# A two-layer language model tower on one core: the second attention's scores one tile sooner, memory columns in two parts, projections shared by four heads, and another order of gathers in the first attention

## The chip, the cores and the metric

The kernel runs on one core of one Trainium2 chip, in one launch. The time is the device time of that core in microseconds (us). The kernel before takes 2597.78 us, the median of three runs (2594.69 to 2600.97). A profiled execution is one more run with the hardware profiler on; every row of the profile below is of that one execution.

The engines are PE (TensorE, matrix products and transposes), PEld (its weight load), DVE (VectorE), ACT (ScalarE), POOL (GpSimd) and SP (SyncE, which here only issues DMAs). Each runs its own list of instructions in order, and they meet at semaphores.

## The reference, cut to what matters

```python
h = _L0_tok_ref(x, L0_tok_W)                     # 16 x 512 tokens, 64 features, gathered from a table
h = h + _L0_attn_ref(_layernorm(h, axis=-1), ...)
h = h + _L0_ffn_ref(_layernorm(h, axis=-1), ...) # routed by sample
h = h + _L1_attn_ref(_layernorm(h, axis=-1), ...)
h = h + _L1_ffn_ref(_layernorm(h, axis=-1), ...)

def _L1_attn_ref(x, ...):                        # b = 16 samples, n = 512, h = 8 heads, hd = 32, m = 4
    qkv = (x @ w_qkv + b_qkv).reshape(b, n, 3, h, hd).transpose(2, 0, 3, 1, 4)
    q, k, v = (qkv[0], qkv[1], qkv[2])
    k = jnp.concatenate([k, mem_k for every sample], axis=2)   # 512 + 4 columns
    v = jnp.concatenate([v, mem_v for every sample], axis=2)
    scores = jnp.einsum('bhnd,bhsd->bhns', q, k) * hd ** (-0.5) * scale
    scores = jnp.where(diag, neg, scores)        # a token doesn't see itself
    vk = jax.lax.top_k(scores, 32)[0][..., -1:]
    attn = jax.nn.softmax(jnp.where(scores < vk, neg, scores), axis=-1)
    out = jnp.einsum('bhns,bhsd->bhnd', attn, v)
    return out.transpose(0, 2, 1, 3).reshape(b, n, h * hd) @ w_proj + b_proj
```

For each of 16 samples, 8 heads and 512 queries the second attention keeps the 32 largest of 516 scores. That selection is what takes the time.

## The kernel before, in words

`tower` runs five phases with a barrier between them: `setup` (weights, the identity matrix, and the gathers of the first 16 token tiles), `attention0`, `router`, `experts`, and `attention1_ffn`, which takes over four fifths of the time. Nothing is scheduled by a planner: every engine's list is written out by hand.

**First attention.** It works on eight pairs of samples. A pair is 8 tiles of 128 tokens. POOL gathers a tile with one indirect DMA (L176 in setup, L281 in the phase), masks padding for a pair (`embed`, L289) and takes the inverse square root for the norm (L294, L296). DVE computes the mean and variance (L340, L343), normalises (`norm1`, L348, and `norm2`, the same line, for the second norm) and takes the maxima of the scores (L365). The mask, square roots and gathers of later pairs stand in one list on POOL.

**Second attention.** A tile is 128 queries of one head, so a head n has tiles j = 0 to 3 and a batch (one sample) has 32 tiles; there are 512. One tile goes through these steps:

1. PE multiplies queries by keys into one of two banks `ps_s` (`score`, L1047), ACT copies the 512 columns to `scores` (L1230). The four memory columns of all four tiles are copied by one ACT instruction (`copy_memory`, L1226).
2. POOL masks the diagonal (L1366) and adds the two halves of the row as integers (`both`, L1372).
3. DVE takes the greater of each pair of columns (`greater`, L1500). POOL subtracts it from the sum, which leaves the lesser (L1380).
4. DVE finds the 32 largest with ten further instructions (L1527 to L1541, the last of which signals `found`). Two tiles are interleaved, the odd one five steps behind. `greater` of a tile two further on stands at step 5 of each tile, right behind another tile's `found`.
5. POOL turns the largest and the 32nd value into factors (L1454), ACT makes the term that pushes dropped scores away (`drop`, L1235), POOL subtracts it (`masked`, L1461), ACT takes the exponential (L1240), PE transposes it (L1054), ACT copies it back (L1245) and PE multiplies by the values (`apply`, L1066).

What POOL, ACT and PE do between two signals `found` is called a slot here, and named by head and tile: slot (4, 1) begins when tile 1 of head 4 is found. In slot (h, j) POOL does L1454, L1380 (for the head after), L1461, and then L1366 and L1372 for tile j of head h + 1. Side work of the second feed-forward layer, for the batch before, is spread over the slots (`side`): on POOL, four additions to routed weights, four scalings of heads, and a chain of three small instructions at (4, 0); on ACT, four-part norms at (3, 1), (3, 3) and (4, 1), and layers at (5, 3) and (6, 1).

Queries and keys are projected per head: `project` (L1034) in slot (h, 3) makes queries and keys of head h + 2 in 64 rows of a bank, and ACT copies them to two tensors (`copy_qk`, L1206, L1207) at the end of the head. The tensors have 128 rows, of which 96 stay zero. SP loads the head's weights and the sample's features before each of them.

## Time and profile before

| | |
|---|---|
| median of three runs | 2597.78 us |
| profiled execution, device time | 2589.25 us |
| its span, first to last instruction | 2587.5 us |
| DVE busy | 2323.8 us, 90% |
| PE busy | 2080.9 us, 80% |
| POOL busy | 1936.2 us, 75% |
| ACT busy | 1800.6 us, 70% |
| mean granted TensorE clock | 0.952 |

The busy shares are of the whole span. An instruction's own duration and the idle time in front of it on its engine are told apart in the profile: "[1.23 <-POOL c_scores L1366]" says that the engine sat idle for 1.23 us until that instruction of POOL ended.

### The profile page before, as it was taken

Reading aid. Unit: us, or ns where it says so; the run is one execution under the profiler, and the core shown is the slowest. Engines: PE = TensorE matmul, PEld = TensorE weight load, DVE = VectorE, ACT = ScalarE, POOL = GpSimd, SP = SyncE. Lnnn points to the kernel's source line nnn. Section 1 sums busy time; section 2 is a strip of 40 time slices with the busy share of each in tenths; the row PEclk is TensorE's granted clock in tenths of the full one; section 3 lists DMA queues with packets and bytes.
Section 4 is the critical chain, followed back from the end, with each engine's and each line's share of the span. In section 5 each row is a group of like instructions: output and inputs, shape, how many; then the busy total and the mean of one; then the engine's idle time right before and its main releaser. Section 6 shows DMA issues by size and latency. Waiting matters only on the chain.

```text
span 2587.5 us, 47962 instructions
## 1 busy us (share of the span) xinstructions
PE 2080.9 (80%) x11402; PEld 1239.3 (48%) x11402; DVE 2323.8 (90%) x8692; ACT 1800.6 (70%) x3653; POOL 1936.2 (75%) x3018
## 2 busy tenths in 40 slices
PE   3673757888888888888888888888888888888885
PEld 1231324555555555555554555454555555555553
DVE  3662969999999999999999999999999999999993
ACT  2342327778787877777777777787877777877774
POOL 6721437888888888888888888888888888887883
PEclk9786879999999999999999999999999999999997
DMA  1000000000000000000000000000000000000000
GB/s 36 16 1 10 21 11 8 11 19 11 20 7 20 10 20 10 18 10 20 10 18 11 9 18 10 20 10 17 10 20 10 20 8 20 10 20 10 21 8 13
DMA packets 58339, 36.82 MB, mean 14 GB/s; under 512 B 37960, under 2 KB 48716, under 8 KB 58285
## 3 DMA queue, kind: packets, MB, share of 16 engines
q1 hardware_dynamic: 55363, 33.53, 5.6%
q0 software_dynamic: 2048, 2.10, 0.4%
q10 hardware_dynamic: 874, 0.58, 0.1%
q8 instruction: 21, 0.34, 0.1%
q14 instruction: 33, 0.27, 0.0%
HBM read 13.91 MB, written 2.10 MB: 6 GB/s over the span
## 4 chain that ended last, share of the span: by engine, by line
DVE 34%; PE 20%; POOL 11%; issue 9%; ACT 7%; SPq 3%; DMA 1%; POOLq 0%; DVEq 0%; ACTq 0%
DVE c_largest L1539 9%; DVE c_left L1537 8%; PE c_ps_o L1066 7%; PE c_ps_s L1047 6%; DVE c_greater L1500 4%; DVE c_left_lesser L1529 4%; POOL c_masked L1461 3%; DVE c_greater L1527 3%; DVE c_greater L1531 3%; DVE c_largest L1541 3%; POOL c_lesser L1380 2%; PE c_ps_t L1054 2%; ACT c_scores L1230 2%; SPq L989 1%; ACT c_expT L1245 1%
## 5 line engine op out<-in xcount | busy, mean ns | idle before, releaser
L1066 PE MATMUL c_ps_o<-c_expT,c_vals 128*33 128x128 f32 x5120 | 670.2, 279 | 239.4 <-ACT c_expT L1245 237.6
L1066 PEld LDWEIGHTS c_ps_o<-c_expT,c_vals 128*33 128x33 f32 x5120 | 528.4, 112 | 518.1 <-ACT c_expT L1245 492.8
L1461 POOL TENSOR_TENSOR c_masked<-c_scores,c_masked 128x516 f32<-128x516 f32 x512 | 655.7, 1281 | 140.0 <-ACT c_masked L1235 127.8
L1047 PE MATMUL c_ps_s<-c_kT,c_qT 128*128 128x512 f32 x1024 | 560.6, 631 | 51.3 <-ACT c_kT L1207 49.8
L1235 ACT ACTIVATE c_masked<-c_scores,c_shift 128x516 f32<-128x516 f32 x512 | 370.1, 723 | 305.6 <-POOL c_shift L1454 305.6
L1537 DVE MATCH_REPLACE8 c_left<-c_largest,c_left 128x274 f32<-128x274 f32 x1024 | 434.9, 425 | 0.0
L1539 DVE MAX8 c_largest<-c_left 128x8 f32<-128x274 f32 x1024 | 433.9, 424 | 0.0
L1380 POOL TENSOR_TENSOR c_lesser<-c_both,c_greater 128x258 int32<-128x258 int32 x512 | 375.1, 733 | 42.2 <-DVE c_greater L1500 2.8
L1240 ACT ACTIVATE c_masked<-c_masked,c_shift 128x516 f32<-128x516 f32 x512 | 370.5, 724 | 36.5 <-POOL c_masked L1461 36.3
L1372 POOL TENSOR_TENSOR c_both<-c_scores 128x258 int32<-128x258 int32 x512 | 360.7, 705 | 42.7
L1230 ACT ACTIVATE c_scores<-c_ps_s 128x512 f32<-128x512 f32 x512 | 300.9, 588 | 129.3 <-PE c_ps_s L1047 129.2
L1245 ACT ACTIVATE c_expT<-c_ps_t 128x640 f32<-128x640 f32 x512 | 357.0, 697 | 23.8 <-PE c_ps_t L1056 23.8
L1054 PE MATMUL c_ps_t<-ident,c_masked 128*128 128x128 f32 x2048 | 330.1, 284 | 9.2 <-ACT c_masked L1240 9.2
L1054 PEld LDWEIGHTS c_ps_t<-ident,c_masked 128*128 128x128 f32 x2048 | 226.8, 142 | 159.3 <-issue 137.4
L1500 DVE TENSOR_TENSOR c_greater<-c_scores 128x258 f32<-128x258 f32 x512 | 244.8, 478 | 60.9 <-POOL c_scores L1366 59.7
L1527 DVE MAX8 c_greater<-c_lesser 128x8 f32<-128x258 f32 x512 | 214.6, 419 | 9.2 <-issue 5.4
L1047 PEld LDWEIGHTS c_ps_s<-c_kT,c_qT 128*128 128x128 f32 x1024 | 158.9, 194 | 131.4 <-ACT c_kT L1207 74.4
L1541 DVE MAX8 c_largest<-c_left 128x8 f32<-128x274 f32 x512 | 221.1, 432 | 0.0
L1454 POOL TENSOR_TENSOR c_shift<-c_largest,c_factors 128x2 f32<-128x2 f32 x512 | 138.7, 271 | 106.3 <-DVE c_largest L1541 100.7
L1537 DVE MATCH_REPLACE8 c_left<-c_largest,c_greater 128x274 f32<-128x274 f32 x512 | 217.2, 424 | 0.0
L1539 DVE MAX8 c_largest<-c_greater 128x8 f32<-128x274 f32 x512 | 217.0, 424 | 0.0
L1531 DVE MAX8 c_greater<-c_left_lesser 128x8 f32<-128x258 f32 x512 | 213.1, 416 | 0.0
(188 smaller groups left out, 2802.5 us busy)
## 6 DMA issues: line engine op xcount, KB each, us to landing
c_x_in<-normedT SPq DMA_DIRECT2D x128, 128.0 KB
c_w_routed<-in_w_routed SPq DMA_DIRECT2D x64, 129.0 KB, 2.1
c_w_qk<-w_qk SPq DMA_DIRECT2D x128, 16.2 KB
c_vals<-mem_v SPq DMA_DIRECT2D x128, 0.5 KB
out<-c_result SPq DMA_DIRECT2D x16, 128.0 KB, 2.0
c_w_vm<-w_vm SPq DMA_DIRECT2D x64, 18.3 KB
e_w<-in_w_b SPq DMA_DIRECT2D x32, 32.5 KB, 1.9
hidden<-in_table,token_ids POOLq DMA_INDIRECT x64
```

What stands on the lines that cost most here:

```text
L1047: nc.tensor.matmul(ps_s[(u + j + 1) % 2][:, :], qT[u][:, j * P:(j + 1) * P], kT[u][:, :], start=True, stop=True).then_inc(s_ps, 1)
L1054: nc.tensor.transpose(ps_t[j % 2][:, c * P:(c + 1) * P], masked[j % 2][:, c * P:(c + 1) * P], t["ident"][:, :])
L1066: last = nc.tensor.matmul(ps_o[0:HV, j * P:(j + 1) * P], vals[u][:, c, :], expT[j % 2][:, c, :], start=(c == 0), stop=(c == T))
L1230: nc.scalar.activation(scores[u][:, j, 0:S], ps_s[(u + j + 1) % 2][:, :], ACT.Copy).then_inc(s_copied, 1)
L1235: nc.scalar.activation(masked[j % 2][:, :], scores[u][:, j, :], ACT.Relu, scale=-STEEP, bias=shift[:, j, 1:2]).then_inc(dropped, 1)
L1240: nc.scalar.activation(masked[j % 2][:, :], masked[j % 2][:, :], ACT.Exp, bias=shift[:, j, 0:1]) \
L1245: nc.scalar.activation(expT[j % 2][:, :, :], ps_t[j % 2][:, 0:(T + 1) * P].rearrange("p (c q) -> p c q", c=T + 1), ACT.Copy).then_inc(expT ...
L1372: nc.gpsimd.tensor_tensor(both[:, j, :], scores[u][:, j, 0:HALF].bitcast(I32), scores[u][:, j, HALF:SK].bitcast(I32), ALU.add).then_inc(su ...
L1380: nc.gpsimd.tensor_tensor(lesser[:, j, :].bitcast(I32), both[:, j, :], greater[:, j, 0:HALF].bitcast(I32), ALU.subtract).then_inc(lesser_r ...
L1461: nc.gpsimd.tensor_tensor(masked[j % 2][:, :], scores[u][:, j, :], masked[j % 2][:, :], ALU.subtract) \
L1537: link(lane, nc.vector.match_replace(left[lane][:, :], eight, source, REMOVED))
L1539: link(lane, nc.vector.max(eight, source))
```

## The change

**Second attention.** Scores, their copy, the diagonal mask and `both` are made one tile sooner: in slot (h, j) ACT and POOL now prepare tile j + 1 of head h + 1, and in slot (h, 3) tile 0 of head h + 2. PE makes a score in the slot before the one in which ACT copies it, but tile 0 in the same slot (h, 3). The memory columns are copied in two parts, tile 0 and tiles 1 to 3, since tile 0 now comes ahead. Four heads share one projection: two products over all 128 rows of a bank (queries of four heads, keys of four heads), in slots (2, 2) and (6, 2). Each head's queries are copied to a tensor of its own with zeros in the other heads' rows, four copies, and the keys of four heads with one copy. The copy of the values moved to slot 1, and SP loads only the features, twice a batch.

```diff
+            def project(b, c):
+                four = slice(c * 4 * HD, (c + 1) * 4 * HD)
+                pe.wait_ge(staged[c], b * 16 + 16)
+                pe.wait_ge(s_copied, (b * 2 + c) * FOUR - 1 + S_CREDIT)
+                nc.tensor.matmul(ps_s[0][:, :], t["w_q"][:, four], x_in[c][:, :], start=True, stop=True).then_inc(s_ps, 1)
+                pe.wait_ge(s_copied, (b * 2 + c) * FOUR + S_CREDIT)
+                nc.tensor.matmul(ps_s[1][:, :], t["w_k"][:, four], x_in[c][:, :], start=True, stop=True).then_inc(s_ps, 1)
...
                 first_batch, first = first, first and hh == 0
-                turns_ahead = None if last and hh >= H - 2 else turns + 1
-                last = last and hh == H - 1
-                if not last:
-                    score(n + 1, 1 - u, 0)
-                if not first:
-                    apply(n - 1, 1 - u, T - 1)
-                if not last:
-                    score(n + 1, 1 - u, 1)
...
+                for j in range(T):
+                    if j == 0:
+                        if not first:
+                            apply(n - 1, 1 - u, T - 1)
                         if not last:
-                            pe.wait_ge(memory_copied, n + 2)
-                        if not first:
-                            queries_first(n - 1).then_inc(v_ps, 1)
-                        else:
-                            pe.sem_inc(v_ps, 1)
-                    if turns_ahead is not None and j + 1 == T:
-                        project(n + 2, u, turns_ahead)
-                        if u == 0:
-                            pe.wait_ge(v_copied, n + 2)
-                            project_values()
-                    apply(n, u, j - 1, turns)
+                            score(b, hh + 1, 2)
+                    elif j == 1:
+                        if not last:
+                            score(b, hh + 1, 3)
+                            pe.wait_ge(memory_copied, (n + 2) * 2)
+                    elif j == 2 and u == 0 and two_more:
+                        if hh == 2:
+                            project(b, 1)
+                        elif hh == 6:
+                            project(b + 1, 0)
+                    elif j == 3 and two_more:
+                        score(b, hh + 2, 0)
+                    if j:
+                        apply(n, u, j - 1, turns)
+                    if j == 3 and two_more:
+                        score(b, hh + 2, 1)
                     turn_over(n, j)
+                    if j == 1 and not first:
+                        pe.wait_ge(outputs_copied, n)
+                        if not last:
+                            pe.wait_ge(vals_copied, n + 2)
+                        queries_first(n - 1).then_inc(v_ps, 1)
+                    elif j == 2 and u == 0 and two_more:
+                        pe.wait_ge(outputs_copied, n + 1)
+                        pe.wait_ge(vals_copied, n + 2)
+                        project_values((hh + 2) % H)
                     side(b, (hh, j), first_batch)
...
+            def copy_qk(b, c):
+                act.wait_ge(s_ps, (b * 2 + c) * FOUR + 1)
+                for i in range(4):
+                    ours = slice(i * HD, (i + 1) * HD)
+                    last = nc.scalar.activation(qT[i][ours, :], ps_s[0][ours, :], ACT.Copy)
+                last.then_inc(s_copied, 1)
+                act.wait_ge(s_ps, (b * 2 + c) * FOUR + 2)
+                nc.scalar.activation(kT[:, :], ps_s[1][:, :], ACT.Copy).then_inc(s_copied, 1)
...
+                n, u, pairs = b * H + hh, hh % 2, b * (H // 2) + 1
                 first_batch, first = first, first and hh == 0
-                ahead = not (last and hh >= H - 2)
-                last = last and hh == H - 1
+                two_more, last = not (last and hh >= H - 2), last and hh == H - 1
                 if not last:
-                    copy_memory(1 - u, pairs)
+                    copy_memory(1 - u, pairs + (hh + 1) // 2, slice(1, T))
                 for j in range(T):
                     drop(n, u, j)
-                    if not last:
-                        copy_scores(n + 1, 1 - u, j)
-                    if j == 1 and not first:
-                        copy_outputs(n - 1)
-                    if j == 2:
+                    if j + 1 < T and not last:
+                        copy_scores(b, hh + 1, j + 1)
+                    elif j + 1 == T and two_more:
...
-                    if not last:
-                        exclude_self(n + 1, 1 - u, j)
-                        add_halves(n + 1, 1 - u, j)
+                    if j + 1 < T and not last:
+                        exclude_self(b, hh + 1, j + 1)
+                        add_halves(n + 1, 1 - u, j + 1)
+                    elif j + 1 == T and two_more:
+                        exclude_self(b, hh + 2, 0)
+                        add_halves(n + 2, u, 0)
                     side(b, (hh, j), first)
```

**First attention.** Setup gathers 8 tiles in place of 16. On POOL the gathers of a pair are broken up, with the square roots ahead of most of them. The first pair runs its four maxima before the second pair's norm, and at the end the last pair's outputs are turned before the second norm of the pair ahead of it.

```diff
+                    pool.wait_ge(gathered[n % 4], (n + 3) // 4 * 16 * TILES)
...
+            for n in range(3):
+                gather(n + 1, range(2))
+                reciprocal_root(0, var1, rstd1, n)
+                gather(n + 1, range(2, TILES))
+                embed(n + 1)
+            gather(4, range(2))
+            for n in range(1, PAIRS):
+                if n + 2 < PAIRS:
+                    reciprocal_root(0, var1, rstd1, n + 2)
+                if n + 3 < PAIRS:
+                    gather(n + 3, range(2, 6))
+                reciprocal_root(1, var2, rstd2, n - 1)
+                if n + 3 < PAIRS:
+                    gather(n + 3, range(6, TILES))
+                    embed(n + 3)
                 if n >= 2:
                     save_normed(n - 2)
-                if n + 3 < PAIRS:
-                    embed(n + 3)
                 if n + 4 < PAIRS:
-                    gather(n + 4, range(T))
-                if n + 2 < PAIRS:
-                    reciprocal_root(0, var1, rstd1, n + 2)
-                if n + 4 < PAIRS:
-                    gather(n + 4, range(T, TILES))
-                if n:
-                    reciprocal_root(1, var2, rstd2, n - 1)
```

**How the rows of PE move.** These are PE's rows in the first batch, head 2, slots 2 and 3 (and before, the first row of head 3). `c_ps_s` is a bank of scores, `c_kT` and `c_qT` are keys and queries, `c_expT` and `c_masked` belong to the exponentials, `c_ps_v` to the values. Before:

```order
L1047 MATMUL c_ps_s1<-c_kT1,c_qT1 128x512
L1066 MATMUL c_ps_o<-c_expT1,c_vals0 33x128 x5
L1054 MATMUL c_ps_t<-ident,c_masked0 128x128 x4
L1056 MATMUL c_ps_t<-ident,c_masked0 4x128
L1034 MATMUL c_ps_s0<-c_x_in0,c_w_qk0 64x512
L1040 MATMUL c_ps_v<-c_w_vm,c_x_in0 128x72 x4
L1066 MATMUL c_ps_o<-c_expT0,c_vals0 33x128 x5
L1054 MATMUL c_ps_t<-ident,c_masked1 128x128 x4
L1056 MATMUL c_ps_t<-ident,c_masked1 4x128
L1047 MATMUL c_ps_s1<-c_kT0,c_qT0 128x512
```

And now, the same two slots:

```order
L1057 MATMUL c_ps_s0<-c_x_in1,w_q 128x512
L1059 MATMUL c_ps_s1<-c_x_in1,w_k 128x512
L1092 MATMUL c_ps_o<-c_expT1,c_vals0 33x128 x5
L1080 MATMUL c_ps_t<-ident,c_masked0 128x128 x4
L1082 MATMUL c_ps_t<-ident,c_masked0 4x128
L1065 MATMUL c_ps_v<-w_vm,c_x_in1 128x72 x4
L1073 MATMUL c_ps_s0<-c_kT,c_qT0 128x512
L1092 MATMUL c_ps_o<-c_expT0,c_vals0 33x128 x5
L1073 MATMUL c_ps_s1<-c_kT,c_qT0 128x512
L1080 MATMUL c_ps_t<-ident,c_masked1 128x128 x4
```

The projection moved from slot 3 into slot 2 and became two products; the values moved behind the transposes of slot 2; the first score of head 4 (the row with `c_qT0`) moved from head 3 into slot 3 of head 2, with a second one behind the next `apply`.

**How the rows of POOL move at the start of the first attention.** `DMA hidden` is a gather, `hidden<-hidden,a_not_pad` the mask, `a_rstd` the inverse square root. Before, behind the first two pairs' masks and roots, from the second to the fourth:

```order
L296 TENSOR_TENSOR a_rstd<-a_var_eps,minus_half 128x8
L281 DMA hidden<-in_table,token_ids 128x64 x8
L289 TENSOR_TENSOR hidden<-hidden,a_not_pad 128x512
L281 DMA hidden<-in_table,token_ids 128x64 x8
L289 TENSOR_TENSOR hidden<-hidden,a_not_pad 128x512
L281 DMA hidden<-in_table,token_ids 128x64 x4
L294 TENSOR_SCALAR a_var_eps<-a_mean_var 128x8
L296 TENSOR_TENSOR a_rstd<-a_var_eps,minus_half 128x8
L281 DMA hidden<-in_table,token_ids 128x64 x4
```

And now, behind the root of pair 0:

```order
L284 DMA hidden<-in_table,token_ids 128x64 x6
L292 TENSOR_TENSOR hidden<-hidden,a_not_pad 128x512
L284 DMA hidden<-in_table,token_ids 128x64 x2
L297 TENSOR_SCALAR a_var_eps<-a_mean_var 128x8
L299 TENSOR_TENSOR a_rstd<-a_var_eps,minus_half 128x8
L284 DMA hidden<-in_table,token_ids 128x64 x6
L292 TENSOR_TENSOR hidden<-hidden,a_not_pad 128x512
L284 DMA hidden<-in_table,token_ids 128x64 x2
L297 TENSOR_SCALAR a_var_eps<-a_mean_var 128x8
```

Before, the root of pair 2 stood behind 20 gathers of the phase; now it stands behind 18, of which 8 are pair 1's, and behind each mask stand two gathers and then a root.

## Rows read from the trace of the kernel before

**Rows 1.** The page: span, busy line, and four of its costliest groups

```profile
span 2587.5 us, 47962 instructions
PE 2080.9 (80%) x11402; PEld 1239.3 (48%) x11402; DVE 2323.8 (90%) x8692; ACT 1800.6 (70%) x3653; POOL 1936.2 (75%) x3018
L1461 POOL TENSOR_TENSOR c_masked<-c_scores,c_masked 128x516 f32<-128x516 f32 x512 | 655.7, 1281 | 140.0 <-ACT c_masked L1235 127.8
L1380 POOL TENSOR_TENSOR c_lesser<-c_both,c_greater 128x258 int32<-128x258 int32 x512 | 375.1, 733 | 42.2 <-DVE c_greater L1500 2.8
L1500 DVE TENSOR_TENSOR c_greater<-c_scores 128x258 f32<-128x258 f32 x512 | 244.8, 478 | 60.9 <-POOL c_scores L1366 59.7
```

**Rows 2.** Busy by stretch: length, each engine's busy us (x instructions), clock, DMA

```profile
378.40:2552.00 2173.60, 1848.82 (x10635) 1140.79 (x10633) 2104.56 (x7712) 1671.72 (x3353) 1774.04 (x2834) 0.99 0.06 14
```

**Rows 3.** DVE's waits from 400 us on: total us, times, longest us

```profile
DVE c_greater L1500 <- POOL c_scores L1366: 48.0, 56, 1.4
```

**Rows 4.** Line 1500 on DVE: ns min/median/max

```profile
L1500 DVE TENSOR_TENSOR c_greater<-c_scores x512: 396/427/831, 378.3 to 2532.4; 128x258 f32<-128x258 f32 x171
```

**Rows 5.** Timeline of POOL, 1537 to 1549: start us, us, line, [idle before]

```profile
1538.26 1.04 POOL L1431 TENSOR_TENSOR c_rstd<-c_var_eps,minus_half 128x4 f32<-128x4 f32 x1 [0.18 <-POOL c_var_eps L1427]
1539.48 0.20 POOL L1435 TENSOR_TENSOR c_shift_n<-c_neg_mean,c_rstd 128x4 f32<-128x4 f32 x1 [0.18 <-POOL c_rstd L1431]
1539.63 0.19 POOL L1454 TENSOR_TENSOR c_shift<-c_largest,c_factors 128x2 f32<-128x2 f32 x1
1540.66 1.27 POOL L1461 TENSOR_TENSOR c_masked<-c_scores,c_masked 128x516 f32<-128x516 f32 x1
1541.89 0.29 POOL L1366 TENSOR_SCALAR_AFFINE_SELECT c_scores<-c_scores 128x128 f32<-128x128 f32 x1
1542.27 0.88 POOL L1372 TENSOR_TENSOR c_both<-c_scores 128x258 int32<-128x258 int32 x1
```

**Rows 6.** Timeline of DVE, 1539 to 1550

```profile
1540.54 0.44 DVE L1541 MAX8 c_largest<-c_left 128x8 f32<-128x274 f32 x1
1542.21 0.43 DVE L1500 TENSOR_TENSOR c_greater<-c_scores 128x258 f32<-128x258 f32 x1 [1.23 <-POOL c_scores L1366]
```

**Rows 7.** Timeline of all engines, 1570 to 1574.5

```profile
1571.34 0.64 POOL L1372 TENSOR_TENSOR c_both<-c_scores 128x258 int32<-128x258 int32 x1
1571.44 0.82 DVE L1500 TENSOR_TENSOR c_greater<-c_scores 128x258 f32<-128x258 f32 x1
1571.94 0.38 POOL L1454 TENSOR_TENSOR c_shift<-c_largest,c_factors 128x2 f32<-128x2 f32 x1
```

**Rows 8.** Timeline of ACT, 1527 to 1545

```profile
1533.24 0.57 ACT L1206 ACTIVATE c_qT<-c_ps_s 32x512 f32<-32x512 f32 x1
1533.82 0.59 ACT L1207 ACTIVATE c_kT<-c_ps_s 32x512 f32<-32x512 f32 x1
1535.62 0.60 ACT L1230 ACTIVATE c_scores<-c_ps_s 128x512 f32<-128x512 f32 x1 [0.39 <-PE c_ps_s L1047]
```

**Rows 9.** Timeline of POOL, 0 to 110

```profile
3.48 1.21 POOL L176 DMA_INDIRECT hidden<-in_table,token_ids  x1 [2.02 <-DMA token_ids<-in_token_ids]
23.16 0.94 POOL L176 DMA_INDIRECT hidden<-in_table,token_ids  x1 [0.30 <-issue]
28.15 2.04 POOL L289 TENSOR_TENSOR hidden<-hidden,a_not_pad 128x512 f32<-128x512 f32 x2 [4.05 <-DVE a_not_pad L396]
69.18 1.68 POOL L296 TENSOR_TENSOR a_rstd<-a_var_eps,minus_half 128x8 f32<-128x8 f32 x1
```

**Rows 10.** Timeline of DVE, 14 to 75

```profile
44.08 1.88 DVE L348 TENSOR_SCALAR a_xn<-hidden,a_mean_var,a_rstd 128x64 f32<-128x64 f32 x8
70.89 1.87 DVE L348 TENSOR_SCALAR a_xn<-hidden,a_mean_var,a_rstd 128x64 f32<-128x64 f32 x8 [14.35 <-POOL a_rstd L296]
```

**Rows 11.** Timeline of DVE, 195 to 218

```profile
202.21 1.87 DVE L348 TENSOR_SCALAR a_x<-hidden,a_mean_var,a_rstd 128x64 f32<-128x64 f32 x8 [7.24 <-PE a_ps_o L428]
208.48 0.69 DVE L382 TENSOR_TENSOR hidden<-a_ps_o,hidden 128x512 f32<-128x512 f32 x1 [4.40 <-PE a_ps_o L480]
```

More of the change, by code:

```diff
@@ L174, in _ @@
             pool.wait_ge(ids_loaded, 16)
-            for tile in range(4 * T):
+            for tile in range(2 * T):
                 nc.gpsimd.indirect_dma_start(
@@ L398, in _ @@
             norm1(0)
+            for k in range(T):
+                maxima(0, k)
             stats1(1)
-            maxima(0, 0)
-            maxima(0, 1)
-            for n in range(PAIRS):
+            norm1(1)
+            scale_values(0)
+            maxima(1, 0)
+            maxima(1, 1)
+            stats1(2)
+            for n in range(1, PAIRS):
                 if n + 1 < PAIRS:
@@ L496, in _ @@
             for n in range(PAIRS):
-                if n + 1 < PAIRS:
+                if n and n + 1 < PAIRS:
                     tokens(n + 1)
@@ L545, in _ @@
             copy_mixT(0)
-            for n in range(PAIRS):
+            for k in range(T):
+                weigh(0, k)
+            copy_xT(1)
+            copy_mixT(1)
+            for n in range(1, PAIRS):
                 weigh(n, 0)
@@ L1327, in head @@
                             act.sem_inc(gate["act"], 1)
-                        copy_values(n + 1, 1 - u, hh, outputs=not first, values=not last)
+                        copy_outputs_first(n, hh)
                     if j:
@@ L1450, in head @@
                 n, u = b * H + hh, hh % 2
-                last = last and hh == H - 1
+                two_more, last = not (last and hh >= H - 2), last and hh == H - 1
                 for j in range(T):
@@ L1566, in restart @@
                 count[0], done[0], done[1] = 0, 0, 0
+            for i in range(4):
+                nc.vector.memset(qT[i][:, :], 0.0)
             for u in range(2):
```

197 lines of the change are left out of this document (98 added, 99 removed).

## The prediction

> **What bounds the kernel now.** I read the page first. DVE is busy 2323.8 of 2587.5 us, more than any other engine [rows 1]. Then the stretches: from the first `greater` at 378.4 us to 2552 us, 2173.6 us, DVE works for 2104.56 us, so it idles for 69 us, while PE, ACT and POOL have 325 to 502 us to spare [rows 2]. This stage runs at DVE's pace, 2104.56 / 512 = 4.1 us a tile, and the most that a reordering can win in it is DVE's idle time and whatever stretches DVE's own instructions.
>
> The waits name the idle time: from 400 us on DVE waits 56 times, 48.0 us in all, for L1366, the diagonal mask of POOL [rows 3]. Over the whole execution it is 59.7 us [rows 1]; the difference is mostly the first `greater` of the stage, a start-up wait that the change leaves. 48 us over 15 batches is 3.2 us a batch. It falls in the batch's middle, where side work makes POOL late: at 1539.48 POOL is still in the chain of small instructions of slot (4, 0), runs `masked` at 1540.66 and the diagonal mask at 1541.89, while DVE has found its tile at 1540.54 + 0.44 = 1540.98 and waits 1.23 us [rows 5, 6].
>
> The timeline shows a second thing that the waits do not. `greater` reads two tensors, and takes 396 ns at least but 478 ns on average and 831 ns at most [rows 1, 4]. Where it takes 0.82 us, POOL's `both` was already running: that ran from 1571.34 to 1571.98, `greater` from 1571.44 to 1572.26, 0.28 us longer than POOL's instruction, and POOL's next instruction was stretched in turn [rows 7]. So `greater` seems to be held until a running POOL instruction ends. The excess over 400 ns, 512 x 0.078 = 40 us, is 2.5 us a batch, inside DVE's busy time.
>
> **The change in the second attention.** The slack of the diagonal mask grows by one tile, 4.1 us, and the longest wait after start-up was 1.4 us [rows 3]. So these waits go: -48 us. What is late next is the question. `greater` now starts right behind `found` whatever POOL is doing, and POOL may be in the middle of `masked`, 1281 ns [rows 1]. Before this could hardly happen, as `greater` waited for the diagonal mask, which stands behind `masked`. The trace has no `greater` beside a `masked`, so I bound it: by nothing from below (then `masked` doesn't hold it), and by 1.28 - 0.12 = 1.16 us from above (as the hold by `both` adds the rest of the POOL instruction less about 0.12 us: 0.54 + 0.28 - 0.40 = 0.42 us in [rows 7]). I take the rule of [rows 7], since both are POOL instructions with two inputs.
>
> At the place of [rows 5, 6] it works out so: `masked` ends at 1541.93, 0.95 us after `found`. Before, DVE waited 1.23 and worked 0.43 us. Now `greater` would take 0.95 + 0.28 = 1.23 us. The gain is 0.43 us, not 1.23.
>
> The Trainium skill (SBUF — State Buffer, "Who interferes with whom") says that a VectorE instruction with two SBUF inputs shares a read port with a GpSimd instruction that reads SBUF, that whoever starts first holds it for its whole instruction, and the other blocks fully. By this rule [rows 7] carry over to `masked` in full, and the upper bound is the one that holds; without it the forecast would be 26 us lower.
>
> What POOL does at a `found` I worked through, slot by slot, for one batch. POOL's five instructions of a slot, from 1539.63 to 1543.15 and 0.24 us of that a hold, take 3.3 us [rows 5], so it regains 0.7 to 0.8 us of lateness a slot; side work costs it 0.4 us (a scaling) to 1.8 us (the chain that begins before 1538.26). ACT is late too where side work stands on it. I add what is new:
>
> - Projection. Before, eight times a batch two copies, 0.58 us each, as the second starts 0.58 us behind the first [rows 8]: 8 x 1.16 = 9.3 us. Now twice five copies, 2 x 5 x 0.58 = 5.8 us. ACT has 3.5 us less, PE likewise (two products twice for eight). But 2.9 us now stand in one slot, (2, 2) and (6, 2), so that `masked` of the next slot is about 2 us late and runs into the following `found`: 0.7 us there and 0.2 us at the second.
> - The first scores of an even head's successor, in slot (h, 3), stand on PE behind the transposes and the values' products of slot 2. ACT waited 0.39 us for PE's first score in [rows 8]; now it waits again, and in (4, 3), behind the late (4, 2), by my walk 1.5 to 2 us. POOL idles meanwhile and enters (5, 0) 2 us late, where two scalings of heads follow. `masked` then straddles three `found`: 0.3 + 0.5 + 0.5 us.
> - All other slots: 2.0 us.
>
> Together 4.2 us a batch for 2.5 before, 1.7 x 15.3 batches = +26 us, an estimate with wide bounds: 0 to +48 (all of the waits given back). I take +26, half way, by the walk. The sum of this stage is -48 + 26 = -22 us.
>
> Cost nothing: the memory columns in two parts (0.1 us more on ACT a head, covered by ACT's 502 us of spare time [rows 2]; if ACT is late it adds to that), the products with four heads' keys (same 128 rows and 512 columns), and SP's list. SP issues two loads of features a batch for eight of each kind, and its load of routed weights, which POOL's side work at (1, 2) awaits, stands behind a wait for an `apply` that PE now does one score sooner: at best 0.7 us a batch of POOL's time, within the bounds.
>
> **The change in setup and the first attention.** Setup's 16 gathers follow each other at (23.16 - 3.48) / 15 = 1.3 us [rows 9], and POOL, the last engine of setup, then starts masking at 28.15. Eight fewer is -10 us. Pair 0 is normalised that much sooner. Pair 1 is not: its last six gathers, 6 x 1.25 = 7.5 us and about 2 us to land, stand behind pair 0's root, and with pair 0's four maxima ahead of its statistics its norm comes at about 45 us (before 44.08 [rows 10]). Pair 2 is: DVE waited 14.35 us until 70.89 [rows 10] for a root that POOL ran at 69.18 [rows 9], behind 20 gathers. Now the masks and gathers of pair 2 end at 54, its statistics follow pair 1's first maxima at about 56 to 58 and the root and norm at 60: -11 us. From there each pair takes what it took. At the end DVE waited 7.24 us and then 4.40 us on PE [rows 11]; with the last outputs turned first, the second of these waits goes: -4 us. Sum -15 us, with bounds from -8 (a pair 2 that gains only setup's gathers less what POOL must now do in the phase) to -22 (both waits of the end). The later phases only move.
>
> **Sum.** -22 - 15 = -37 us. The profiled execution took 2589.25 us, 1.75 us more than its span, so it would take 2552. The median of the runs shown is 8.5 us above it, so the forecast is 2597.8 - 37 = 2561 us.
>
> **Rivals.**
>
> A. The lock takes all: every wait for the diagonal mask comes back as a `greater` held by `masked`. For it: three of the waits are behind a late `masked`. Against: two kinds of waits (after the old chain project, copy, score, copy) had POOL idle. Then only the front gains: 2598 - 15 = 2583.
>
> B. `masked` doesn't hold `greater`. For it: no row shows it. Then 2598 - 48 - 15 = 2535, and with the larger gain at the front 2528.
>
> C. Slower. The lump of five copies in (2, 2) and (6, 2), 2.9 us, with the late first scores, makes ACT and PE so late that the following slots pile up, and `greater` is held, or DVE waits at L1527 for `lesser`, which POOL makes at the start of each slot. L1527 decides where POOL enters a slot over 4.2 us after its `found` (a tile's 4.1 us are 5.5 of DVE's steps; it starts that tile seven steps, 5.2 us, later, and POOL needs 0.9 us for the shift and `lesser`, 0.73 us of it the latter [rows 1]). Slower by 0.2% takes 5 + 15 + 48 = 68 us, 4.5 us a batch over the 2.5: four full holds of 1.16 us more. By my walk the latest entry is 2.4 us. 2603 to 2615.
>
> D. The scores are not sooner for DVE, as PE's first score in (h, 3) waits for the keys: then DVE would still wait at L1500. PE's rows have that score a head sooner, and the walk leaves 3 us. That would give 2583 too; it goes with A.
>
> **How the numbers follow.** Forecast (2545 to 2575) 0.52; A and D 0.22; B 0.16; C 0.10. About 0.2% (5 us) is what can be told from no change. Faster by over that, below 2592.6: the forecast, B and nearly all of A, 0.84. Within it: 0.08. Slower: 0.08. The range that leaves out no more than 2 in 10 runs from B's 2528 to 2592, and the forecast's own is 2545 to 2575.
>
> **What would show it.** DVE's wait at the line of `greater` for POOL after 400 us falls from 48.0 us to under 5. The mean of `greater` rises from 478 to about 530 ns with single ones over 1 us; if it stays under 490, B is right, if it is over 560, A. The busy time of the others of DVE's instructions stays. DVE's wait for the root, 14.35 us, is gone, and the first attention starts 10 us and ends about 15 us sooner. Waits at the first line of DVE's ten (max of `lesser`) over 10 us would speak for C. The forecast is wrong if PE's clock falls in the stretches behind the projection, or if new idle time shows on DVE at another line.

## The result

The changed kernel took 2658.3 us (2647.8 to 2672.3, 4 executions), the kernel before 2596.6 us (2594.7 to 2601.0) beside it. The ratio is 1.0239, with a 95% interval of 1.0180 to 1.0298: 62 us slower, where 37 us faster was forecast, and outside the range of 2528 to 2592.

From the page of the changed kernel: the span, the engines' busy times, the queue that brings instructions, and DVE's two lines.

```profile
span 2664.9 us, 47545 instructions
PE 2037.1 (76%) x11274; PEld 1260.3 (47%) x11274; DVE 2353.2 (88%) x8692; ACT 1758.1 (66%) x3685; POOL 1895.8 (71%) x3018
...
q14 instruction: 177, 1.45, 0.2%
...
L1577 DVE MAX8 c_greater<-c_lesser 128x8 f32<-128x258 f32 x512 | 214.4, 419 | 119.8 <-issue 89.5
L1550 DVE TENSOR_TENSOR c_greater<-c_scores 128x258 f32<-128x258 f32 x512 | 278.3, 544 | 10.6 <-POOL c_scores L1411 10.6
```

Against [rows 1]: DVE is 29 us busier and its idle time is 48 us longer. `greater` takes 544 ns for 478, and its idle time has fallen from 60.9 to 10.6 us. L1577, the first line of DVE's ten, L1527 before, now waits 119.8 us, and 89.5 of them for nothing that the profile shows. The page of before had this row for the same queue, a fifth of the packets:

```profile
q14 instruction: 33, 0.27, 0.0%
```

The stretch of the second attention in the changed kernel, from its first `greater` to DVE's end (length, then busy us of PE, PEld, DVE, ACT, POOL, clock), answers to [rows 2]:

```profile
360.30:2629.20 2268.90, 1802.58 (x10505) 1160.48 (x10503) 2132.52 (x7712) 1627.48 (x3381) 1732.92 (x2833) 0.97 0.03 7
```

It starts 18.1 us sooner and lasts 95.3 us longer. DVE works 28.0 us more in it and idles 136.4 us for 69.0, 67.3 us more. DVE's waits in the changed kernel from 400 us to its end (total us, times, longest), for [rows 3]:

```profile
DVE c_greater L1577 <- issue: 89.5, 26, 3.6
DVE c_greater L1577 <- POOL c_lesser L1425: 26.4, 14, 3.4
DVE c_inv L1598 <- ACT c_heads L1252: 14.5, 8, 8.3
DVE c_greater L1550 <- POOL c_scores L1411: 0.6, 1, 0.6
```

The wait for the diagonal mask is gone, 0.6 us for 48.0. What came is in the timeline of POOL and DVE around one of these 26 waits:

```profile
1073.35 0.73 POOL L1425 TENSOR_TENSOR c_lesser<-c_both,c_greater 128x258 int32<-128x258 int32 x1
...
1075.62 0.43 DVE L1591 MAX8 c_largest<-c_left 128x8 f32<-128x274 f32 x1
1075.98 0.40 DVE L1550 TENSOR_TENSOR c_greater<-c_scores 128x258 f32<-128x258 f32 x1
1079.73 0.43 DVE L1577 MAX8 c_greater<-c_lesser 128x8 f32<-128x258 f32 x1 [3.35 <-issue]
```

This is where DVE's loop over four heads jumps back (30 turns for 120 of the 128 heads, so 29 jumps). The trace has 29 such pauses, one about every 70 us, of 3.3 to 3.6 us, three of them put down to POOL, and none in the unrolled heads. In the one shown it was not POOL: its `lesser` for this tile had ended at 1074.08.

One sign that the prediction named as speaking against it is there as well: PE's granted clock. Its mean in the stage is 0.97 for 0.99 [rows 2]. By samples, each from its first `greater` to that of the next, it differs more; two of them, and a stretch of the first, which begins just behind a pause that ended at 1149.09:

```profile
1055.30:1198.90 143.60, 114.81 (x656) 73.91 (x655) 133.23 (x484) 101.26 (x212) 108.66 (x178) 0.94 0.03 7
1339.00:1478.50 139.50, 111.16 (x662) 71.68 (x661) 132.42 (x483) 102.25 (x215) 108.65 (x179) 0.99 0.03 7
...
1151.00:1157.00 6.00, 5.09 (x24) 4.34 (x25) 6.00 (x25) 2.19 (x4) 3.18 (x6) 0.50 0.00 1
```

There the clock was at the lower of its two levels, 1.2 for 2.4 GHz. Of the fourteen samples behind the first, eight have a granted clock of 0.94 to 0.96 and take 141.1 to 144.6 us, six have 0.98 to 1.00 and take 139.4 to 140.7.

### The profile page after: what moved, and what is told of

Read it like the earlier page. It is cut to its first block, busy times and chain, and to the rows that moved or that the text cites. A ratio compares the mean times of both kernels' runs of the same rounds, so it can differ in the third digit from the quotient of the medians.

```text
span 2664.9 us, 47545 instructions
## 1 busy us (share of the span) xinstructions
PE 2037.1 (76%) x11274; PEld 1260.3 (47%) x11274; DVE 2353.2 (88%) x8692; ACT 1758.1 (66%) x3685; POOL 1895.8 (71%) x3018
## 3 DMA queue, kind: packets, MB, share of 16 engines
q14 instruction: 177, 1.45, 0.2%
## 4 chain that ended last, share of the span: by engine, by line
DVE 45%; PE 17%; issue 11%; ACT 7%; POOL 4%; SPq 2%; DMA 1%; DVEq 1%; POOLq 0%; ACTq 0%
DVE c_largest L1589 12%; DVE c_left L1587 11%; PE c_ps_o L1092 6%; DVE c_greater L1550 6%; PE c_ps_s L1073 5%; DVE c_left_lesser L1579 5%; DVE c_greater L1577 4%; DVE c_greater L1581 4%; DVE c_largest L1591 4%; ACT c_expT L1280 2%; PE c_ps_t L1080 2%; ACT c_scores L1265 2%; POOL c_lesser L1425 1%; PE c_ps_f L1134 1%; SPq L1004 1%
## 5 line engine op out<-in xcount | busy, mean ns | idle before, releaser
L1092 PE MATMUL c_ps_o<-c_expT,c_vals 128*33 128x128 f32 x5120 | 684.3, 283 | 453.6 <-ACT c_expT L1280 396.9
L1092 PEld LDWEIGHTS c_ps_o<-c_expT,c_vals 128*33 128x33 f32 x5120 | 535.6, 114 | 741.0 <-ACT c_expT L1280 543.4
L1073 PE MATMUL c_ps_s<-c_kT,c_qT 128*128 128x512 f32 x1024 | 573.9, 644 | 0.6 <-ACT c_kT L1242 0.6
L1275 ACT ACTIVATE c_masked<-c_masked,c_shift 128x516 f32<-128x516 f32 x512 | 370.6, 724 | 26.6 <-POOL c_masked L1506 25.0
L1417 POOL TENSOR_TENSOR c_both<-c_scores 128x258 int32<-128x258 int32 x512 | 338.8, 662 | 42.6
L1080 PEld LDWEIGHTS c_ps_t<-ident,c_masked 128*128 128x128 f32 x2048 | 242.9, 145 | 205.9 <-issue 193.1
L1080 PE MATMUL c_ps_t<-ident,c_masked 128*128 128x128 f32 x2048 | 331.0, 286 | 10.6 <-ACT c_masked L1275 10.4
L1577 DVE MAX8 c_greater<-c_lesser 128x8 f32<-128x258 f32 x512 | 214.4, 419 | 119.8 <-issue 89.5
L1550 DVE TENSOR_TENSOR c_greater<-c_scores 128x258 f32<-128x258 f32 x512 | 278.3, 544 | 10.6 <-POOL c_scores L1411 10.6
L1411 POOL TENSOR_SCALAR_AFFINE_SELECT c_scores<-c_scores 128x128 f32<-128x128 f32 x512 | 163.9, 320 | 151.8 <-ACT c_scores L1265 131.1
L1579 DVE MATCH_REPLACE8 c_left_lesser<-c_greater,c_lesser 128x258 f32<-128x258 f32 x512 | 208.3, 407 | 0.0
```

The costliest lines, as they stand in the source:

```text
L1073: nc.tensor.matmul(ps_s[j % 2][:, :], qT[hh % 4][:, j * P:(j + 1) * P], kT[:, :], start=True, stop=True).then_inc(s_ps, 1)
L1080: nc.tensor.transpose(ps_t[j % 2][:, c * P:(c + 1) * P], masked[j % 2][:, c * P:(c + 1) * P], t["ident"][:, :])
L1092: last = nc.tensor.matmul(ps_o[0:HV, j * P:(j + 1) * P], vals[u][:, c, :], expT[j % 2][:, c, :], start=(c == 0), stop=(c == T))
L1275: nc.scalar.activation(masked[j % 2][:, :], masked[j % 2][:, :], ACT.Exp, bias=shift[:, j, 0:1]) \
L1550: nc.vector.tensor_tensor(greater[:, j, 0:HALF], scores[u][:, j, 0:HALF], scores[u][:, j, HALF:SK], ALU.max) \
```

## The experiments

In the compiled program DVE's loop has 288 instructions before and 295 after: `pair` waits twice a head for memory columns in the changed kernel, once in the one before. It starts six instructions further on, for the same reason. The first runs ask whether its size and place make the pause.

**DVE's loop moved.** `a_p64` is the changed kernel, `b_p16` and `b_p64` are the kernel before, with 64, 16 and 64 more instructions ahead of DVE's loop (the edit has twice as many waits, and two of them come out as one instruction: the page of `a_p64` counts 47609 instructions, that of the changed kernel 47545):

```
             dve.wait_ge(made, 1)
+            for _ in range(128):
+                dve.wait_ge(cleared, 2)
             pair(0, 0, 0)
```

> The changed kernel with 64 more instructions on DVE, each two waits on a semaphore that is long satisfied, ahead of its loop over heads; nothing else. Theory L (the loop's code): at the jump back to the start of its loop DVE stands still for 3.3 us, 30 times, because the start of the loop's code is no longer held in the engine and is fetched again; whether it is depends on where the loop stands in the program, and 64 instructions further on it is held. Then the pauses of 3.3 us fall to 0.3 us or less, the instruction packets from 177 to about 35, and the time is 2658 - 30 x 3.1 = 2565 us. Theory P (POOL is late, rival C of the prediction): DVE's waits at the first line of its ten are for `lesser` in slots behind the lump of copies, and what stands ahead of the loop is of no matter: 2655 to 2662 us with the same 120 us of waits.

> The kernel before with 16 such instructions ahead of DVE's loop. Its loop has 7 instructions fewer than that of the changed kernel, and starts 6 sooner. Theory L: 16 instructions further on it no longer fits, DVE stands still for 3.3 us at each of its 30 jumps back, the instruction packets rise from 33 to about 180, and the time rises by some 90 us, to about 2685. Theory P: 2597 us, as the kernel before.

> The kernel before with 64 such instructions ahead of DVE's loop, a control for the two others. Theory L: the loop fits again, and the instructions run where DVE waits for the first scores: 2597 to 2601 us, no pauses at the jump. If instead any added instructions cost (by more code, or by the waits themselves), it is at least as slow as the kernel with 16 of them.

Measured: `a_p64` 2632.2 us, ratio to before 1.0127 (1.0109 to 1.0144); `b_p16` 2682.4 us, 1.0306 (1.0283 to 1.0328); `b_p64` 2598.5 us, 0.9993 (0.9980 to 1.0007). From the page of `b_p16` and its waits of DVE from 400 us on:

```profile
q14 instruction: 178, 1.46, 0.2%
...
DVE c_greater L1527 <- issue: 79.9, 29, 3.0
DVE c_greater L1500 <- POOL c_scores L1366: 65.2, 96, 1.4
```

So sixteen instructions ahead of an unchanged loop make the kernel before 80 us slower, and sixty-four do not: the place of the loop decides, not what is in it. With 29 jumps that is 2.8 us a jump, and 145 more packets, five a jump. In the changed kernel place and length have both moved, so that its loop ends 13 instructions further on; no run takes out the second wait alone. The Trainium skill (Runtime: NRT & Kernel Launch, "Instruction fetch mechanics") says that an engine holds a small window of its program, filled in order and in blocks, and that a jump back to a block outside the window has to wait for a fetch. The runs agree; the packets here are 8.2 KB each (1.45 MB by 177).

But `a_p64` is not 2565. From its page, and its waits of DVE from 400 us on:

```profile
q14 instruction: 33, 0.27, 0.0%
...
L1550 DVE TENSOR_TENSOR c_greater<-c_scores 128x258 f32<-128x258 f32 x512 | 292.4, 571 | 10.1 <-POOL c_scores L1411 10.1
L1577 DVE MAX8 c_greater<-c_lesser 128x8 f32<-128x258 f32 x512 | 214.5, 419 | 25.5 <-POOL c_lesser L1425 25.0
...
DVE c_inv L1598 <- ACT c_heads L1252: 55.7, 31, 10.3
DVE c_greater L1577 <- POOL c_lesser L1425: 21.8, 18, 2.2
```

The pauses are gone and cost only 29 us (1.0239 to 1.0127, with an interval of about 13 to 45), not 93, as they had covered other waits. The largest is that for the sums of heads at the reciprocal (L1598), four steps behind the jump: 55.7 us for 14.5. In the two traces, 37 us apart, it adds up: some 100 us of pauses went, and 41 us came at the reciprocal, 14 as holds of `greater` (571 ns for 544) and 5 at `lesser`. Before, there was one wait at this line, 8.8 us, behind the last head at the end of the stage, and every kernel here has it (8 to 10 us).

Part of the 29 us is PE's clock. In `a_p64` thirteen of the fourteen samples have a granted clock of 0.98 to 1.00 and take 137.4 to 140.4 us, 1.0 us less on average than the changed kernel's six at that clock, 15 us in all; the rest of the 37 are the changed kernel's eight slow samples, about 3 us more each, for one here. Its four executions say the same: 2667 and 2672 us at a mean clock of 0.938, 2650 and 2648 at 0.946 and 0.948. `b_p16`, the other kernel with pauses, has 0.96 in its second attention. So the low clock comes with the pauses; by what it comes no run shows.

**Which order makes the wait at the reciprocal.** Four variants of `a_p64`. `copy2` copies one head's queries of four and leaves the others at zero:

```
-                for i in range(4):
+                for i in range(1):
```

> The changed kernel, shifted by 64 instructions (2632 us), in which ACT copies the queries of only the first of four heads, so that the lump is two copies (1.2 us) for five (2.9 us); the other heads' queries stay zero, which leaves work out. Theory C (the lump makes POOL and ACT late in the slots behind it): entries of POOL fall under 3 us behind `found` in slots (3, 0) to (4, 2) (now 3.0 to 4.5), DVE's waits for `lesser` (21.8 us) go and those for the sums of heads (55.7 us, 31 times) fall to under 20 us: 2632 - 22 - 35 = 2575, with the holds of `greater` perhaps 2570. Rival O (the order on PE, where the sums of heads now come behind the transposes of slot 1): the lump costs only the 22 us: 2610.

`qf` puts the product that turns a head's outputs back where it stood:

```
+                    if j == 1 and not first:
+                        ... queries_first(n - 1).then_inc(v_ps, 1)
                     if j:
                         apply(n, u, j - 1, turns)
                     ...
                     turn_over(n, j)
-                    if j == 1 and not first:
-                        ... queries_first(n - 1).then_inc(v_ps, 1)
```

> The same shifted kernel with the product that turns a head's outputs moved back ahead of `apply` in slot (h, 1) on PE, where it stood before the change. Theory O: DVE's 31 waits for the sums of heads, 55.7 us, are due to this order and go, but for the one of 9 us at the start: 2632 - 45 = 2587. Theory C: where the wait is longest, in slot (4, 2), ACT copies the sums only behind a late drop and a late copy of scores, so that a sooner product gains under 0.5 us each: 2620 to 2632.

`pair4` has `PAIR_AT` 4 for 5:

> The same shifted kernel with `greater` one step sooner on DVE, ahead of `found` for behind it (PAIR_AT 4 for 5). Theory H (`greater` is held by POOL's instructions with two inputs: masked, both, lesser): its mean, 571 ns for 400 alone, changes, since it now meets another part of POOL's slot; where POOL is 1 to 2 us late it meets `lesser` and the shift rather than `masked`. Estimate 490 ns, 2632 - 512 x 0.08 = 2591 us if it all comes back. If the holds only fall elsewhere, or POOL is then held in turn, the mean stays within 30 ns and the time at 2632.

`a_p64_rows`, the variant with 32 rows, copies the queries of four heads to one tensor and multiplies `qT[0][32 rows of the head]` by the same 32 rows of `kT`:

> The same shifted kernel with the queries of four heads copied in one instruction to one tensor and the score products over the head's own 32 rows of queries and keys, so that the lump is two copies and nothing is padded; all work is done. Theory C: as with the two copies, 2570 to 2580. If the product over 32 rows takes longer than that over 128 (630 ns for 128x512 now) or PE's clock falls further below 0.95, PE becomes later and the time stays above 2600.

Measured: `copy2` 2637.5 us, 1.0162 (1.0146 to 1.0179); `qf` 2590.1 us, 0.9976 (0.9966 to 0.9986); `pair4` 2634.9 us, 1.0148 (1.0131 to 1.0165); the variant with 32 rows 3617.2 us, 1.387. The order on PE was it: `qf` gains 39 us by the ratios, theory O, though by waits less than it said. Of `qf`, DVE's waits from 400 us on, and the page's row of `greater`:

```profile
DVE c_inv L1598 <- ACT c_heads L1252: 37.5, 16, 8.3
DVE c_greater L1577 <- POOL c_lesser L1425: 15.7, 14, 1.2
...
L1550 DVE TENSOR_TENSOR c_greater<-c_scores 128x258 f32<-128x258 f32 x512 | 278.3, 544 | 9.6 <-POOL c_scores L1411 9.6
```

Waits of 18 us went at the reciprocal, 6 at `lesser`, and 14 us of holds, 38 in all. The 2.0 us in head 5 of each sample stay (15 of the 16 waits; the 8.3 us are the end's, not the start's, as two of the expectations have it). The lump of copies, theory C, cost nothing: without three of the copies the waits are 53.5 and 21.2 us. In slot (2, 3) of a sample `masked` then starts 3.0 us behind `found` for 4.9, but the diagonal mask at 6.7 us in both, as the scores that it waits for come no sooner. `pair4` only moved the waits (40.6 at the reciprocal, 28.5 and 7.2 at L1577, 13.7 at `greater`), with the mean of `greater` at 555 ns for 571. With 32 rows the product takes 993 ns for 630 on average, and the granted clock is 0.64 for 0.95; at least it takes 587 for 592, so it is the clock that makes it slow.

Why the 2.0 us stay shows in the timeline of `a_p64` in slots (4, 1) and (4, 2), where `found` ends at 1132.97 and 1136.97:

```profile
1136.05 1.04 POOL L1476 TENSOR_TENSOR c_rstd<-c_var_eps,minus_half 128x4 f32<-128x4 f32 x1 [0.18 <-POOL c_var_eps L1472]
1137.43 0.19 POOL L1499 TENSOR_TENSOR c_shift<-c_largest,c_factors 128x2 f32<-128x2 f32 x1
1138.45 0.43 DVE L1577 MAX8 c_greater<-c_lesser 128x8 f32<-128x258 f32 x1 [1.15 <-POOL c_lesser L1425]
1140.59 1.43 ACT L1318 ACTIVATE c_xn<-c_h,c_shift_n,c_rstd 128x64 f32<-128x64 f32 x4
1141.92 0.72 ACT L1270 ACTIVATE c_masked<-c_scores,c_shift 128x516 f32<-128x516 f32 x1
1142.53 0.59 ACT L1265 ACTIVATE c_scores<-c_ps_s 128x512 f32<-128x512 f32 x1
1143.01 0.27 ACT L1252 ACTIVATE c_heads<-c_ps_v 128x132 f32<-128x132 f32 x1
1143.43 0.25 DVE L1598 RECIPROCAL c_inv<-c_heads 128x16 f32<-128x16 f32 x1 [1.97 <-ACT c_heads L1252]
```

POOL enters slot (4, 1) at 1137.43, 4.46 us behind its `found`, still in the side work of (4, 0). DVE waits 1.15 us for `lesser`; ACT, behind POOL, its norm of 1.43 us, a drop and a copy, copies the heads at 1143.01, and DVE waits 1.97 us more: 3.1 us a sample, where DVE had waited 3.2 us a sample for the diagonal mask.

**Is DVE's work still what sets the stage?** Two variants of `qf` move the reciprocal (`if invert and k == 8`, `== 12`), one makes `greater` cheaper:

```
-nc.vector.tensor_tensor(greater[:, j, 0:HALF], scores[u][:, j, 0:HALF], scores[u][:, j, HALF:SK], ALU.max)
+nc.vector.tensor_scalar(greater[:, j, 0:HALF], scores[u][:, j, 0:HALF], 1.0, None, ALU.mult)
```

> The shifted kernel with the product ahead of `apply` (2590 us), and DVE's reciprocal of the sums four pairs of steps later in its head (step 8 for 4), about 3 us. Theory N (DVE's wait of 2.0 us at the reciprocal, 15 times, is a wait of its own): the waits for the sums, 37.5 us with the 8.3 at the start, go but for that one, 2590 - 29 = 2561. Theory S (between slots (2, 3) and (4, 2) the chain of POOL, ACT and PE is longer than DVE's work, so that DVE must wait for it somewhere): the wait moves to `lesser`, whose 15.7 us rise to 35 or more, and the time stays above 2580.

> The same with the reciprocal at step 12, so that POOL's scaling of heads in slot (5, 0) may have to wait for it. By theory N as with step 8 or up to 5 us slower; by theory S also above 2580.

> The kernel with the product ahead of `apply`, in which `greater` is a copy of the first half of the scores in place of the maximum of both halves: one input for two; the rest runs on, and the maximum is left out. Theory H (only an instruction with two inputs is held by POOL's): the mean of this line falls from 544 ns to 400 or less and none is over 450, the time to 2590 - 512 x 0.14 = 2516 us, less what comes back as waits. If it is held as before, the mean stays above 500 ns and the time at 2590.

Measured: 2591.6 us, 0.9965 (0.9949 to 0.9981); 2589.5 us, 0.9955 (0.9940 to 0.9970); and 2586.7 us, 0.9945 (0.9925 to 0.9965). Of `g1`, the page's row and DVE's waits:

```profile
L1550 DVE TENSOR_SCALAR c_greater<-c_scores 128x258 f32<-128x258 f32 x512 | 221.7, 433 | 17.8 <-POOL c_scores L1411 17.8
...
DVE c_greater L1577 <- POOL c_lesser L1425: 49.4, 38, 1.6
DVE c_inv L1598 <- ACT c_heads L1252: 40.3, 23, 8.3
DVE c_greater L1550 <- POOL c_scores L1411: 8.2, 11, 0.8
```

DVE has 57 us less to do (278.3 less 221.7), and the time falls by 8 us by the ratios, 3 by the medians: the rest is waits. With the reciprocal at step 8 its 15 waits go, 29 us, and nothing is gained beyond the intervals: `lesser` takes 26.6 us for 15.7 (less than the 35 expected), and `greater` 582 ns for 544, 19 us. That is theory S: in this kernel the chain of POOL, ACT and PE sets the stage, and DVE waits at whichever line it meets, though it is still busy for 2132 of the stage's 2190 us. On the kernel before nothing like `g1` was run; its rows speak for DVE there. POOL's waits from 400 to 2540 us, first before, then `qf`:

```profile
POOL c_masked L1461 <- ACT c_masked L1235: 126.1, 233, 1.6
POOL c_shift L1454 <- DVE c_largest L1541: 95.2, 159, 1.6
POOL c_scores L1366 <- ACT c_scores L1230: 41.9, 55, 1.6
```

```profile
POOL c_masked L1506 <- ACT c_masked L1270: 201.5, 292, 2.8
POOL c_scores L1411 <- ACT c_scores L1265: 109.8, 136, 3.4
POOL c_shift L1499 <- DVE c_largest L1591: 19.2, 31, 1.3
```

POOL had waited 95.2 us for `found`, that is, for DVE. Now it waits for DVE 19.2 us, and for copied scores 109.8 for 41.9.

**The first attention alone.** `b_front` is the kernel before with the changed setup and `attention0`.

> The kernel before with the change's setup and first attention alone; its second attention and the place of DVE's loop in the program are untouched. The changed kernel's trace has the second attention begin 18 us sooner. If that gain is real by itself: 2597 - 17 = 2580 us, with the stage from the first `greater` as long as before (2173 us). If the later phases give it back (a slower clock of PE after the shorter start), 2590 or more.

Measured: 2586.7 us, 0.9943 (0.9920 to 0.9967), 15 us faster than before; with `vp` below it is the fastest that does all the work. DVE's work in its second attention is that of before (2104.5 us), in a stage of 2181.0 us for 2173.6, a difference well within that between executions (2578 to 2591 us):

```profile
363.80:2544.80 2181.00, 1857.80 (x10635) 1145.77 (x10633) 2104.47 (x7712) 1671.24 (x3353) 1771.26 (x2834) 0.98 0.06 14
```

**The first scores behind the values' products.** `vp` is `qf` with two moves: on PE `project_values` of an even head stands ahead of `apply` in slot (h, 2), and on ACT `copy_outputs_first` of an even head stands at the end of slot (h, 1), which frees the bank.

```
+                    if j == 2 and u == 0 and two_more:
+                        ... project_values((hh + 2) % H)
                     if j:
                         apply(n, u, j - 1, turns)
                     ...
                     turn_over(n, j)
-                    if j == 2 and u == 0 and two_more:
-                        ... project_values((hh + 2) % H)
```

> The shifted kernel with the turning product ahead of `apply` (2590 us), in which PE also makes the values' products of two heads ahead of `apply` in slot (h, 2) for behind the transposes, and ACT copies an even head's turned outputs at the end of slot (h, 1), which frees the bank for them. Theory S with its place named: in slots (2, 3), (4, 3), (6, 3), (0, 3) POOL idles 1.4 to 2.7 us for the first scores of the head after the next, which stand on PE behind eight products (1.0 us) that stand behind the transposes. POOL's waits for copied scores fall from 109.8 us to 70 or less, and as the chain of POOL, ACT and PE sets the stage, the time falls by 10 to 30 us: 2560 to 2580. Rival: the drop on ACT that POOL waits for (201.5 us) is what binds, whatever PE does sooner: 2585 to 2595.

> The same with DVE's reciprocal at step 12 for 4. If the earlier products shorten the chain between slots (2, 3) and (4, 2) by less than DVE waits there (2.0 and 1.1 us a batch), this changes nothing, as without them; if by more, the two waits left are the reciprocal's own and it gains up to 15 us over the kernel beside it.

Measured: 2582.6 us, 0.9950 (0.9931 to 0.9968), and 2584.9 us, 0.9948 (0.9931 to 0.9965). That is 7 us below `qf` by the ratios, less than the 10 to 30 expected, with intervals that just overlap; it is 13 us faster than before and 76 faster than the changed kernel. The reciprocal's 15 waits are gone in `vp`, so moving it has nothing left to gain, and the mean of `greater` is 577 ns for 544, 17 us of them back. Of `vp`, POOL's waits from 400 to 2540 us:

```profile
POOL c_masked L1508 <- ACT c_masked L1270: 223.0, 292, 2.5
POOL c_scores L1413 <- ACT c_scores L1265: 81.9, 110, 2.9
```

28 us of the waits for scores went, to 81.9 where 70 or less was expected, and the waits for the drop took 21 back, as the rival had it in part. What in the drop's chain binds next wasn't tried.

## Where the prediction failed

By the ratios the 62 us are made up so: setup and first attention -15 (`b_front`), DVE's loop fetched again, with the clock that falls with it, +29 with an interval of about 13 to 45 (the changed kernel less `a_p64`), the place of the turning product +39, 34 to 44 (`a_p64` less `qf`), and what is left of the second attention's change, +9 with an interval of about 2 to 15 (`qf` less `b_front`). The prediction had -15, 0, 0 and -22.

1. **"Cost nothing: the memory columns in two parts."** This step failed first. I priced it on ACT, where it is cheap. On DVE it is a second wait a head, seven instructions more in the loop and six ahead of it, and the loop is then no longer held in full: 29 us here, and 80 us where no other wait lies beside it (`b_p16`). The prediction took a fall of PE's clock for a sign against it but had no term for one. The trace before had a wait to ask about, at the same jump:

```profile
DVE c_greater L1527 <- issue: 5.4, 19, 0.3
```

It marks the jump, and not how near the limit the loop is: `b_p64`, moved well away, has it too (7.3 us, 24 times).

2. **The place of `queries_first` has no term.** The diff moves it behind `apply` and the transposes of slot (h, 1), and I listed who waits for the diagonal mask, but not who waits for the turned outputs: ACT's copy and, behind it, DVE's reciprocal, whose only wait in the trace before was that behind the last head. It is 39 us, the largest item.

3. **The waits for the diagonal mask go, -48.** They went (0.6 us left), and the question "what is late next" was asked only of the holds. The answer was wrong in kind: the view of spare time in [rows 2] was read as slack, but in slots (2, 3) to (4, 2) the chain from `found` over POOL, ACT and PE to the next scores is as long as DVE's tiles. The wait of 3.2 us a sample came back as 3.1 us at `lesser` and the reciprocal, and `g1`, a variant of `qf`, shows that DVE's time hardly counted there (8 us for 57).

4. **`greater` held by `masked`, +26.** The mechanism was right, the size too low. POOL's and DVE's rows in the changed kernel:

```profile
1203.29 1.28 POOL L1506 TENSOR_TENSOR c_masked<-c_scores,c_masked 128x516 f32<-128x516 f32 x1 [0.15 <-ACT c_masked L1270]
1203.41 1.45 DVE L1550 TENSOR_TENSOR c_greater<-c_scores 128x258 f32<-128x258 f32 x1
```

`masked` ends at 1204.57 and `greater` 0.29 us later, for 0.28 in [rows 7]. Rival B falls. The mean was put at 530 ns: 544 gives 512 x 0.066 = +34 us, 571 with the loop held +48, the upper bound and rival A's price. The rule of the Trainium skill (SBUF — State Buffer, "Who interferes with whom"), that whoever starts first keeps the shared port for its whole instruction, agrees with these two rows.

5. **The first scores of an even head's successor.** Their lateness was named, but priced in (4, 3) alone. In `qf` POOL waits for scores 68 us longer in all, and `vp` returns 7 us of time for 28 of waits. The lump of five copies, on which the step and rival C leaned, cost nothing that `copy2` could find; the late scores beside it may have hidden it.

6. **Setup and first attention, -15.** Right in size (interval -21 to -9), not in each step. Pair 2's norm starts at 56.94 for 70.89, 14 us sooner where 11 was said:

```profile
41.52 1.87 DVE L351 TENSOR_SCALAR a_xn<-hidden,a_mean_var,a_rstd 128x64 f32<-128x64 f32 x8 [2.15 <-POOL a_rstd L299]
56.94 1.87 DVE L351 TENSOR_SCALAR a_xn<-hidden,a_mean_var,a_rstd 128x64 f32<-128x64 f32 x8 [2.13 <-POOL a_rstd L299]
```

Pair 1's starts at 41.52 where I had 45. At the end the second of two waits was to go, 4 us; both got shorter, 1.96 and 3.67 us (at 185.80 and 191.35) for 7.24 and 4.40 [rows 11], 6 us. The second attention's first `greater` is 14.5 us sooner in `b_front` (363.9) and 18.1 in the changed kernel, whose own start-up is so 3.6 us shorter.

Rival C was given 0.10 and had the right side and sign, waits over 10 us at the first of DVE's ten lines. Its point was also met: POOL enters slot (4, 1) 4.46 us behind `found` in most samples, and single slots over 7 us behind, where my walk had 2.4 at the latest. The trace before speaks against that walk already, as 1539.63 in [rows 5] is 3.2 us behind the `found` of (4, 1):

```profile
1536.03 0.43 DVE L1541 MAX8 c_largest<-c_left 128x8 f32<-128x274 f32 x1
```

And the point lies lower than the 4.2 us of the prediction. In the rows of `a_p64` above DVE is ready for `lesser` at 1138.45 - 1.15 = 1137.30, 4.33 us behind `found`, not 5.2, and POOL needs 1.02 us from its entry: DVE waits from an entry of 3.3 us on, which the kernel before missed by 0.1. But most of the price had other causes. The sign named for it could not tell them apart: 89.5 of the 119.8 us at that line were not for POOL.

## What to carry to other kernels

An edit that adds instructions to a hardware loop, even satisfied waits, is to be counted against what the engine holds of its program: look for a wait for nothing at the first line of the loop's body once a turn, and for the packets of the instruction queue, and move the loop to test it. Read PE's granted clock sample by sample too, as it can fall where another engine pauses. Before the waits of the binding engine are booked as gained, make its work shorter in an experiment: if the time stays, another chain is as long, and the waits will come back at another line. And for each product or copy that an edit moves back, list all who wait for it, the rare ones too.

## What the runs showed of the hardware

A jump back whose target isn't held stops DVE for 2.5 to 3.0 us in `b_p16` and 3.3 to 3.6 us in the changed kernel, for a loop of 288 instructions as of 295, by its place: `b_p16` stands still at each turn, `b_p64` and the kernel before for no more than 0.3 us. A copy with one input is held by POOL as well: in `g1` line 1550 takes 264 ns at least, 281 in the middle and 1357 at most:

```profile
L1550 DVE TENSOR_SCALAR c_greater<-c_scores x512: 264/281/1357, 361.5 to 2529.0; 128x258 f32<-128x258 f32 x171
```

The Trainium skill (SBUF — State Buffer, "Who interferes with whom") says so of copies and `tensor_scalar` in their two-port modes, though no run here shows the mode. I had expected that two inputs were needed. POOL's diagonal mask, which has one input, holds too: in the changed kernel a `greater` that began at 1282.29, with 0.22 us of the mask to go, took 0.49 us. And a product over 32 rows in place of 128 with zeros isn't cheaper here: 993 ns on average for 630, with PE's granted clock near the lower of its levels in this row of that kernel's page (tenths of full speed, 40 slices), so padding with zeros was worth its copies:

```profile
PEclk8877555666666566666556666556666655666666
```
